# The time step's softplus in a state-space layer: its sums by identity matmuls on TensorE

### What is the reference?

```python
def _mamba(h, w_in, conv_w, conv_b, w_xp, w_dt, b_dt, A_log, D_skip, w_out):
    ...
    u = jax.nn.silu(xconv)
    dbc = u @ w_xp
    dt = jax.nn.softplus(dbc[:, :DT_RANK] @ w_dt + b_dt)
    B = dbc[:, DT_RANK:DT_RANK + D_STATE]
    C = dbc[:, DT_RANK + D_STATE:]
    A = -jnp.exp(A_log)
    dA = jnp.exp(dt[:, :, None] * A[None])
    dBu = dt[:, :, None] * B[:, None, :] * u[:, :, None]
    def step(hst, inp):
        dAt, dBut, Ct = inp
        hst = dAt * hst + dBut
        return (hst, hst @ Ct)
    _, ys = lax.scan(step, jnp.zeros((D_INNER, D_STATE), h.dtype), (dA, dBu, C))
    y = ys + u * D_skip
    y = y * jax.nn.silu(z)
    return y @ w_out
```

### Which lines change?

The three VectorE passes that add the terms are taken out. ScalarE, after each logarithm, turns 1 + e in place into 1 − (1 + e), and TensorE adds the four terms relu, ln, 1 − (1 + e) and e of a half by identity matmuls into the PSUM banks in front (two banks, four matmuls of 512 columns each); ScalarE then copies the sum to `dt4`. VectorE keeps the product dt·u. The parts are queued behind these steps: TensorE's sums at 26 and 28, ScalarE's copies at 28 and 30, VectorE's product at 30 as before. For the first piece both halves' sums stand at tile 24 of phase d, the copies at tile 26, the product at tile 28.

```diff
-        PE_AHEAD = {8: range(8), 10: range(8, 16), 12: range(16, 18), 14: range(18, 20), 16: range(20, 22), 18: [22], 20: [23]}
-        ACT_AHEAD = {11: [0], 13: [1], 15: [2], 17: [3], 19: [4], 21: [5], 23: [6], 24: [7, 8], 25: [9, 10], 26: [11, 12]}
-        DVE_AHEAD = {27 + k: [k] for k in range(4)}
+        PE_AHEAD = {8: range(8), 10: range(8, 16), 12: range(16, 18), 14: range(18, 20), 16: range(20, 22), 18: [22], 20: [23], 26: [24], 28: [25]}
+        ACT_AHEAD = {11: [0], 13: [1], 15: [2], 17: [3], 19: [4], 21: [5], 23: [6], 24: [7, 8], 25: [9, 10], 26: [11, 12], 28: [13], 30: [14]}
+        DVE_AHEAD = {30: [0]}
...
-        PE_D = {10: range(16), 12: range(16, 20), 14: range(20, 22), 16: range(22, 24)}
-        ACT_D = {10: range(2), 12: range(2, 4), 14: [4], 16: [5, 6], 18: [7, 8], 20: [9, 10], 22: [11, 12]}
-        DVE_D = {24: [0], 26: [1], 28: [2, 3]}
+        PE_D = {10: range(16), 12: range(16, 20), 14: range(20, 22), 16: range(22, 24), 24: range(24, 26)}
+        ACT_D = {10: range(2), 12: range(2, 4), 14: [4], 16: [5, 6], 18: [7, 8], 20: [9, 10], 22: [11, 12], 26: [13, 14]}
+        DVE_D = {28: [0]}
...
+                elif k >= 24:
+
+                    h = k - 24
+                    p.wait_ge(S["m_sp"], c * NH + NH)
+                    if h == 0 or part is not None:
+                        p.wait_ge(S["m_dtE"], c * NH + NH)
+                    else:
+                        p.wait_ge(S["m_dtc"], c * NH + h)
+                    passed(p)
+                    terms = (half(dt4, a, h), lnw[:, h, :], half(dtu4, a, h), ex[:, h, :])
+                    for b in range(TB):
+                        for n, term in enumerate(terms):
+                            ins = p.matmul(PS[:, front(h) + b, :], idf[:], term[:, b * BANK:(b + 1) * BANK], start=(n == 0), stop=(n == 3))
+                    ins.then_inc(S["m_dts"], 1)
...
+                elif k >= 13:
+                    h = k - 13
+                    s.wait_ge(S["m_dts"], c * NH + h + 1)
+                    passed(s)
+                    s.activation(half(dt4, a, h), front[h], ACT.Copy).then_inc(S["m_dtc"], 1)
...
-                        s.activation(lnw[:, h, :], w, ACT.Ln).then_inc(S["m_sp"], 1)
+                        ch(s.activation(lnw[:, h, :], w, ACT.Ln))
+                        passed(s)
+                        s.activation(w, w, ACT.Identity, bias=1.0, scale=-1.0).then_inc(S["m_sp"], 1)
...
-                if k == 0:
-                    v.wait_ge(S["m_sp"], c * NH + NH)
-                    ins = v.scalar_tensor_tensor(out=ex, in0=halves(dtu4, a), scalar=1.0, in1=ex, op0=ALU.subtract, op1=ALU.subtract)
-                else:
-                    v.wait_ge(S["m_lp"], c * 3 + (CR["m_lp"] + k))
-                    if k == 1:
-                        ins = v.tensor_tensor(ex, lnw, ex, ALU.subtract)
-                    elif k == 2:
-                        v.wait_ge(S["m_dtE"], c * NH + NH)
-                        ins = v.tensor_tensor(halves(dt4, a), halves(dt4, a), ex, ALU.add)
-                    else:
-                        v.tensor_tensor(halves(dtu4, a), halves(dt4, a), halves(u4, a), ALU.mult).then_inc(S["m_dtu"], 1)
-                        return
-                ins.then_inc(S["m_lp"], 1)
+                v.wait_ge(S["m_dtc"], c * NH + NH)
+                v.tensor_tensor(halves(dtu4, a), halves(dt4, a), halves(u4, a), ALU.mult).then_inc(S["m_dtu"], 1)
```

More of the change, by code:

```diff
@@ L196, in build @@
             "d_ldM0", "d_ldM1", "d_prod", "d_ta", "d_var", "d_std", "d_x", "d_xTp", "d_xTe",
-            "m_x", "m_u", "m_z", "m_sz", "m_dbc", "m_dbcE", "m_dt", "m_sp", "m_dtu", "m_dtE", "m_lp", "m_bcS", "m_B0", "m_B1", "m_B2", "m_B3", "m_C0", "m_C1", "m_C2", "m_C3", "m_r",
+            "m_x", "m_u", "m_z", "m_sz", "m_dbc", "m_dbcE", "m_dt", "m_sp", "m_dtu", "m_dtE", "m_dts", "m_dtc", "m_bcS", "m_B0", "m_B1", "m_B2", "m_B3", "m_C0", "m_C1", "m_C2", "m_C3", "m_r",
             "m_dA", "m_dBu", "m_h", "m_st", "m_hC", "m_y", "m_yg", "m_yo", "m_o", "m_var", "m_std", "m_x3", "m_out", "m_s0")}
@@ L228, in build @@
         PER = NH * DS
-        CR = {"m_h": 2, "m_dBu": NB, "m_hC": NB, "m_st": 4, "m_y": NHC, "m_yg": 2 * NH, "m_o": 2, "m_yo": 2, "m_x3": 2, "m_lp": 3,
+        CR = {"m_h": 2, "m_dBu": NB, "m_hC": NB, "m_st": 4, "m_y": NHC, "m_yg": 2 * NH, "m_o": 2, "m_yo": 2, "m_x3": 2,
               "m_bcS": 16, "m_out": 32}
@@ L328, in ahead @@
                         p.wait_ge(S["m_o"], c + (CR["m_o"] - 1))
-                        p.wait_ge(S["m_dtE"], c * NH)
+                        p.wait_ge(S["m_dtc"], c * NH)
                     elif k == 8 and part is None:
@@ L375, in tail @@
             def tail(c, a, more, early):
-                p.wait_ge(S["m_dtE"], c * NH + (2 * NH if more else NH))
+                p.wait_ge(S["m_dtc"], c * NH + (2 * NH if more else NH))
                 p.wait_ge(S["m_yg"], c * NH + (CR["m_yg"] + NH))
@@ L385, in mamba_pe @@
                 return ahead(part, 0, 0)
-            chunks(p, ahead, 24, steps, tail, c0)
+            chunks(p, ahead, 26, steps, tail, c0)
         def mamba_scalar(s, ch, c0, part=None):
@@ L404, in ahead @@
                     s.wait_ge(S["m_dbc"], c + 1)
-                    s.wait_ge(S["m_lp"], c * 3 + (CR["m_lp"] - 1))
+                    s.wait_ge(S["m_dts"], c * NH)
                     s.wait_ge(S["m_bcS"], c * 16 + CR["m_bcS"])
@@ L410, in ahead @@
                     if h == 0:
-                        ch.begin(a, 3 * NH)
+                        ch.begin(a, 4 * NH)
                         s.wait_ge(S["m_x3"], c + (CR["m_x3"] - 1))
@@ L474, in mamba_scalar @@
                 s.wait_ge(S["d_xTe"], NT)
-            chunks(s, ahead, 13, steps, tail, c0)
+            chunks(s, ahead, 15, steps, tail, c0)
             ch.close(NCH)
@@ L562, in mamba_vector @@
                 return ahead(part, 0, 0)
-            chunks(v, ahead, 4, steps, tail, c0)
+            chunks(v, ahead, 1, steps, tail, c0)
             ct.close(NCH)
```

### Where does the old version spend its time?

One profiled execution on the slowest core, in us unless ns is written; L12 is line 12 of the kernel. 1 busy time (PEld: TensorE's weight loads), 2 busy tenths in 40 slices (PEclk: granted clock), 3 DMA queues, 4 the chain that ended last, 5 costly groups with the idle time before them and its releaser, 6 DMA issues.

```text
span 1676.4 us, 29749 instructions
## 1 busy us (share of the span) xinstructions
PE 1335.5 (80%) x9426; PEld 955.3 (57%) x9426; DVE 1273.8 (76%) x2058; ACT 723.9 (43%) x1079; POOL 347.4 (21%) x202
## 2 busy tenths in 40 slices
PE   6288988888888999997998997789477766956454
PEld 5177777777776999996887776533133232313122
DVE  3799999999995666664554323699987996898795
ACT  3666756666662111111222255436434723652321
POOL 0000000000000000000000000165645663564562
PEclk8589999999998999998998999889878978987898
DMA  5156655555543434432332222577647864774772
GB/s 181 75 209 233 236 225 225 225 225 225 225 175 131 158 143 152 158 135 101 123 122 94 113 90 98 179 259 255 242 150 262 284 222 167 257 267 164 266 275 88
DMA packets 82397, 310.76 MB, mean 185 GB/s; under 512 B 10521, under 2 KB 19489, under 8 KB 78241
## 3 DMA queue, kind: packets, MB, share of 16 engines
q1 hardware_dynamic: 82338, 310.11, 51.4%
HBM read 273.88 MB, written 36.19 MB: 185 GB/s over the span
## 4 chain that ended last, share of the span: by engine, by line
PE 40%; DVE 24%; issue 23%; ACT 5%; POOL 3%; DMA 2%; DVEq 2%; SPq 0%; ACTq 0%; POOLq 0%
PE PS L1049 9%; PE PS L1012 7%; PE PS L1016 7%; DVE mT L519 4%; DVE y L525 4%; PE PS L994 3%; POOL s2T L487 3%; PE PS L373 3%; DVE s2T L1316 2%; PE PS L332 2%; ACT PS L443 1%; PE PS L381 1%; PE PS L987 1%; DVE s1r L1296 1%; PE PS L1032 1%
## 5 line engine op out<-in xcount | busy, mean ns | idle before, releaser
L373 PE MATMUL PS<-mT,idf 128*128 128x512 f32 x512 | 286.2, 697 | 165.4 <-DVE mT L519 165.4
L487 POOL TENSOR_TENSOR s2T<-feat,adjt 128x1024 f32<-128x1024 f32 x128 | 321.0, 2508 | 420.1 <-DMA adjt<-scratch_bc 212.4
L525 DVE TENSOR_TENSOR_SCAN y<-PS,state,s2T 128x1024 f32<-128x1024 f32 x128 | 299.1, 2338 | 40.8 <-POOL s2T L487 20.8
L373 PEld LDWEIGHTS PS<-mT,idf 128*128 128x128 f32 x512 | 102.1, 215 | 345.4 <-DVE mT L519 250.3
L443 ACT ACTIVATE PS<-y2b,Aneg 128x1024 f32 (+1 forms) x128 | 142.1, 1116 | 249.9 <-DVE y L525 224.8
L1049 PE MATMUL PS<-y,mT 128*128 128x256 f16 x2048 | 244.8, 281 | 4.1 <-DVE y L1445 2.0
L1049 PEld LDWEIGHTS PS<-y,mT 128*128 128x128 fp8e4 x2048 | 204.3, 101 | 35.3 <-issue 5.6
L519 DVE TENSOR_TENSOR mT<-y,adjt 128x1024 f32<-128x1024 f32 x128 | 177.2, 1385 | 19.5 <-PE PS L373 19.5
L1142 ACT ACTIVATE s1T<-PS 128x1024 fp8e4<-128x1024 bf16 x128 | 130.7, 1023 | 134.7 <-PE PS L987 134.7
L994 PE MATMUL PS<-y,s2T 128*128 128x262 f16 x1024 | 151.3, 295 | 8.8 <-DVE s2T L1316 8.7
L1296 DVE SCALAR_TENSOR_TENSOR s1r<-adjt 128x4096 bf16<-128x4096 f32 x32 | 141.6, 4424 | 9.1 <-DVE deg L1334 5.1
(11 more groups left out here) (201 smaller groups left out, 1526.8 us busy)
## 6 DMA issues: line engine op xcount, KB each, us to landing
adjt<-scratch_bc SPq DMA_DIRECT2D x256, 512.0 KB, 4.5
adjt<-in_adj_dram SPq DMA_DIRECT2D x32, 2048.0 KB, 7.7
mT<-scratch_mT SPq DMA_DIRECT2D x96, 512.0 KB, 3.2
scratch_s1T<-s1T SPq DMA_DIRECT2D x32, 512.0 KB, 2.7
scratch_mT<-mT SPq DMA_DIRECT2D x32, 512.0 KB, 3.9
s1T<-scratch_s1T SPq DMA_DIRECT2D x32, 512.0 KB, 3.6
tails<-in_L_gnn_h_dram SPq DMA_DIRECT2D x32, 64.0 KB, 1.7
out_dram<-s1r SPq DMA_DIRECT2D x4, 512.0 KB, 3.8
```

The lines of the kernel that those rows point to most:

```text
L373: ins = p.matmul(PS[:, sums_at(h) + b, :], idf[:], hC[i % NHC][:, b * BANK:(b + 1) * BANK], start=False, stop=(n == DS - 1))
L487: g.tensor_tensor(dBu[:, i % 2, :], half(dtu4, a, h), BC[:, i % NB, 0, :], ALU.mult).then_inc(S["m_dBu"], 1)
L525: v.tensor_tensor_scan(hh[:, i % 4, :], decay(i), dBu[:, i % 2, :], state[:, i:i + 1], ALU.mult, ALU.add).then_inc(S["m_h"], 1)
```

### How fast was the old version?

| | |
|---|---|
| Median of three runs | 1670.99 us (1669.76 to 1676.67) |
| The profiled execution | 1678.3 us, its span 1676.4 us, mean granted clock 0.905 |
| PE busy | 1335.5 us (80%) |
| DVE busy | 1273.8 us (76%) |
| ACT busy | 723.9 us (43%) |
| POOL busy | 347.4 us (21%) |

### What was predicted before the run?

The prediction took VectorE to set the pace where the change acts. Passes saved −19, transition waits +18, first piece +12 and boundaries −6 summed to +5 us, so 1676 us, range 1663 to 1689.

### Faster or slower?

Change in run time: +0.68%.

The kernel became slower: 1681.81 us median of 15 runs (1676.68 to 1690.61) against 1670.99 us of 15 runs of the kernel before (1664.02 to 1680.50). The ratio is 1.0068, with a 95% interval of 1.0050 to 1.0085.

What follows compares the result with a forecast made beforehand.

Steps and rivals of the forecast that it cites:

- The cost ahead of the scans: First piece's sums in the last adjacency product, where TensorE is busy 59.51 of 60 us: +14, less 2, so +12 us.
- VectorE's lighter queue: In the last adjacency product, VectorE having less queued for the first piece takes 2 us off the +14.
- The three VectorE passes, −19 us: At three transitions between pieces, three passes of 2.11 us each go from VectorE: −19 us.
- the new waits, +18 us: At each of three transitions, waits of 3, 2 and 1 us for decays and VectorE's product: 6 us each, +18.
- ScalarE's order: At a transition, ScalarE's in-order copy waits for the first half's sums, so step 29's decay ends some 3 us late.
- The two added scalings at the transitions: At a transition, ScalarE's two scalings delay step 27's decay by 2.5 us, 1 us past need.
- What the boundaries would give back, −6 us: At three boundaries between pieces, a TensorE kept active shortens VectorE's 4.71 us hold-up by 2 us each: −6 us.

Runs made afterwards that it cites:

- second trace of the kernel before: The kernel before run once more with no edit, for another trace of it: 1669.27 us.
- one term in four: Changed kernel with TensorE adding only relu of the four terms, 4 matmuls a piece in place of 16: 1657.20 us against 1670.55 us of the kernel before, ratio 0.9921.

### Why the prediction came out right, and where one step of it failed

The main cause: the sums of the first piece, 16 identity matmuls of 512 columns, take 13.73 us on TensorE between two tiles of the adjacency product ahead of the scans. Meanwhile ScalarE waited 11.61 us and VectorE 14.83 us for what follows, so little of the sums was hidden. The first scan starts at 1095.56 us, 12.6 us later than in the second trace of the kernel before (1082.96 us) and 9.3 us later than in the first (1086.28 us). With that part alone undone the kernel took 1669.93 us, ratio 1.0006 to the kernel before; with that part alone made it took 1681.46 us, ratio 1.0081; the whole change stands at 1.0068.

- **The cost ahead of the scans, forecast at +12 us: right in size, but by parts that missed and cancelled.** The forecast took 14 us for sixteen matmuls from a row in which two take 1.98 us, but eight times 1.98 is 15.8 us, so the 14 does not follow from that row; back to back a matmul took 0.86 us and the sixteen 13.73 us. It took TensorE as full from a stretch with 59.51 of 60 us busy (940 to 1000 us), but the sums stand some 40 us later, and from 1020 to 1085 us TensorE was busy 49.58 of 65 us in the same trace. The cost was near the full length all the same, as the other engines waited for the sums. The two added scalings, put at nothing here, lie in front of a tile's ScalarE work, and the sums begin 3.1 us later, 2.6 of them by TensorE's longer wait for it (6.63 us in place of 4.00). VectorE's lighter queue was put at 2 us; the rest of the phase behind the sums was 4.3 us shorter. So 3.1 + 13.7 − 4.3 = 12.6 us, and that the forecast of 12 is so near is in part luck. With one term in four, 12 matmuls fewer, 10.7 us came back.
- **The three VectorE passes, −19 us, and the new waits, +18 us: right.** A transition, the last steps of a piece, in which the next piece's time step is finished, lasts 26.52 us from the scan of step 26 to that of step 31, before 26.33 us; all three are alike. The waits came where they were put: scan 27 0.95 us for its decay (forecast 1), scan 29 3.20 us (forecast 3), the product dt·u 2.20 us (forecast 2).
- **Why ScalarE's order makes those waits: right, but not the whole of it.** The decay of step 29 was queued behind a copy that stood 7.26 us waiting for TensorE, and was 3.20 us late. The Trainium skill, in TensorE: Matmul & The Clock Gate, section "Architectural detail: the array is 16× 32×32, not 1× 128×128", says that ScalarE and VectorE work through their queues strictly first in, first out; by that, the trace agrees, with those 7.26 us. With ScalarE's copies and VectorE's product dt·u queued one step later scan 31 came 7.3 us earlier, yet the next piece started at the same time (130.62 us after the first scan of its piece, against 130.76), and the kernel took 1688.31 us. So a second limit lies behind the first: sums, copy, dt·u, GpSimd's product and the next scan form a chain that the sums' length sets. With one term in four a transition was 5.4 us shorter.
- **The two added scalings at the transitions: right.** They were put at 2.5 us between the logarithms and the next decay, 1 us past need. In the trace each is 1.06 us long, and the next decay came 0.95 us late. The Trainium skill, in ScalarE: Activation LUTs, section "Table sets: the hidden batching unit", says that cheap functions such as identity are in every table set; the trace agrees, as the logarithms and scalings run with one table load of 1.28 us before the first and one after the last.
- **What the boundaries would give back, −6 us: this step failed.** A granted clock of 0.51 behind the old transitions, and a wait of 4.71 us there, were read as the result of VectorE's passes leaving TensorE idle. They came from one run. In a second run of the kernel before, the output projection, whose matmuls stand at each boundary between pieces, took 3.81 us at two of three boundaries where it had taken 6.7, and VectorE's waits for TensorE at its products with C were 10.6 us in place of 19.5; the changed kernel has 10.7. At the last boundary the granted clock is 0.83 in the second run and 0.83 after the change. The busier transitions did raise the clock while they lasted (0.99 from 1490 to 1521 us, against 0.74 from 1490 to 1516 us in the first run), but not behind them. Nor does the time show a gain: with only the transitions changed, where the forecast's terms give −19 + 18 − 6 = −7 us, the kernel took 1669.93 us against 1668.35 us, and the interval of the ratio (0.9984 to 1.0029) is −2.7 to +4.8 us. With old transitions and new ones behind the changed first piece the scans took the same 554.4 and 554.7 us. Without this step the sum is −19 + 18 + 12 = +11 us, and the medians differ by 10.8. With it the forecast was +5 us and gave a time within 0.5% more weight (0.45) than a slower one (0.38); measured is slower by 0.68%.

In the changed kernel's trace the scans from first to last are 2.6 us shorter than in the second trace of before, though its transitions are 0.6 us longer in sum. The kernel with only the first piece changed, and so the old transitions, is 2.9 us shorter there too, so the transitions aren't the reason. In the changed kernel 2.0 us of it lie in the second piece, behind the first boundary, where the projection took 5.34 us in place of 6.48; whether that is the run or the later start is open.

### What carries over to other kernels?

Before work moves from a busy engine to another, count in which stretch each copy of it will stand: here three of four copies moved to where TensorE had room (busy 13.72 of 25 us) and came out even, and the fourth stood where the other engines could only wait for it and cost nearly its whole length. A busy share read in one stretch doesn't hold for another stretch of the same phase. A wait that an in-order engine takes for the new producer can eat what the old engine saves, and once the wait is moved in the queue, the chain behind the producer may hold the end just the same; shorten the producer first. A rise or fall of the granted clock in one trace is a term of a sum only when a second trace of the same kernel shows it.

### What did the runs show of the hardware?

- The same instructions at the same place, after the same idle time of 3.14 us, ran at different clocks in two runs of one kernel: 32 records of the projection took 6.70 us at a granted clock of 0.55 (1525.0 to 1531.8 us) and 3.81 us at 1.00 (1518.4 to 1522.3 us).
- After 7.69 us of idle time ahead of it the projection took 6.55 us, and 6.46 and 6.72 us at the other two boundaries of that kernel, where TensorE had idled 7.68 and 7.89 us.
- An identity matmul of 512 columns in fp32 takes 0.86 us at the full clock, in two records; four of them to add four terms of one bank take 3.4 us, while one VectorE pass of 2048 elements took 2.28 us and covered four banks' worth of columns.
